# Order of requests and place of the layer norm scalars in a routing stage

### What does this kernel compute?

```python
def _layernorm(x, axis=-1, eps=1e-05):
    m = jnp.mean(x, axis=axis, keepdims=True)
    v = jnp.var(x, axis=axis, keepdims=True)
    return (x - m) / jnp.sqrt(v + eps)
...
        logits = xt @ gate_w + gate_b
        probs = jax.nn.softmax(logits, axis=-1)
        top_w, top_i = jax.lax.top_k(probs, K)
        ...
        pos_all = jnp.cumsum(oh, axis=0) - 1
        pos = jnp.take_along_axis(pos_all, flat_e[:, None], axis=1)[:, 0]
        valid = pos < C
        ...
        xe = jnp.zeros((E, C, D), x.dtype).at[flat_e, pos_d].add(x_rep, mode='drop')
        he = jax.nn.gelu(jnp.einsum('ecd,edf->ecf', xe, w1) + b1[:, None, :], approximate=False)
        ye = jnp.einsum('ecf,efd->ecd', he, w2) + b2[:, None, :]
...
    x = x + 0.5 * _L0_ffn_ref(_layernorm(x, axis=-1), ...)
    x = x + _L0_attn_ref(_layernorm(x, axis=-1), ...)
    x = x + 0.5 * _L0_ffn_ref(_layernorm(x, axis=-1), ...)
```

### What was edited?

The diff keeps four chunks of x in flight with a semaphore for each, in both mixtures, and requests the first four before the fills of the slots. In the first mixture (`mix is None`) the scalars of the layer norm go from GpSimd to VectorE, where 1/sqrt(v + eps) is made from a first guess on the bits and three Newton steps, 13 instructions per chunk. The hardware loops over the chunks are written out on ScalarE, VectorE and GpSimd, in both mixtures.

```diff
-        x_loaded = [sem("x_loaded0"), sem("x_loaded1")]
+        XA = 4
+        x_loaded = [sem(f"x_loaded{i}") for i in range(XA)]
...
-                per = -(-len(fills) // (NCH - 1))
-                fill_with = {c: fills[(c - 1) * per:c * per] for c in range(1, NCH)}
+                per = -(-(len(fills) - 5) // (NCH - 3))
+                fill_with = {c: fills[5 + (c - 3) * per:5 + (c - 2) * per] for c in range(3, NCH)}
+                fill_with[2] = fills[:5]
...
-            def steps(fori, step):
-
-                last = NCH // 2 - (1 if mix is None else 2)
-                for par in range(2):
-                    step(par, 0, par)
-                with fori(1, last) as j:
-                    for par in range(2):
-                        step(2 * j + par, j, par)
-                for c in range(2 * last, NCH):
+            def steps(step):
+
+                for c in range(NCH):
                     step(c, c // 2, c % 2)
...
-                    for c in range(NCH):
-                        j, par = c // 2, c % 2
-                        if mix is not None:
-                            if c >= 2:
-                                sp.wait_ge(r_seen, c - 1)
-                            sp.dma_start(R[:, c * CT:(c + 1) * CT, :], r_v[c]).then_inc(r_loaded[par], 16)
+                    def load_x(c):
+                        if c >= XA:
+                            own_wait(sp, spare_s, x_seen, c - XA + 1)
+                        sp.dma_start(X[:, c * CT:(c + 1) * CT, :], x_v[c]).then_inc(x_loaded[c % XA], 16)
+
+                    def load_r(c):
                         if c >= 2:
-                            sp.wait_ge(x_seen, c - 1)
-                        sp.dma_start(X[:, c * CT:(c + 1) * CT, :], x_v[c]).then_inc(x_loaded[par], 16)
-                        if c == 0:
...
-                        if f == 0 and c > 0:
-                            if c == 1:
-                                sp.wait_ge(zeros_ready, 3)
+                            own_wait(sp, spare_s, r_seen, c - 1)
+                        sp.dma_start(R[:, c * CT:(c + 1) * CT, :], r_v[c]).then_inc(r_loaded[c % 2], 16)
+
+                    if mix is not None:
+                        load_r(0)
+                    load_x(0)
+                    sp.dma_start(gate_w[:], w["gate_w"]).then_inc(gw_loaded, 16)
+                    sp.dma_start(gate_b[:], w["gate_b"].partition_broadcast(P)).then_inc(gb_loaded, 16)
+                    if mix is not None:
+                        sp.dma_start(nw_b[:], nw.partition_broadcast(P)).then_inc(nwb_loaded, 16)
+                        sp.dma_start(nb_b[:], nb.partition_broadcast(P)).then_inc(nwb_loaded, 16)
+                        load_r(1)
+                    for c in range(1, XA):
+                        load_x(c)
+                    if f == 0:
+                        sp.wait_ge(zeros_ready, 3)
+                    for c in range(2, NCH):
+                        if f == 0:
                             for dst, z, src, filled in fill_with[c]:
                                 sp.dma_start(dst[z], src[:]).then_inc(filled, 16)
+                        if mix is not None:
+                            load_r(c)
+                        if c + 2 >= XA and c + 2 < NCH:
+                            load_x(c + 2)
...
+                    def token_scalars(c, j, par):
+
+
+                        if not (isinstance(j, int) and j == 0):
+                            own_wait(dve, spare_d, xn_ready, c - 1)
+                        own_wait(dve, spare_d, mv_done, c + 1)
+                        ch = Chain(dve, newton, NEWTON_STEPS * c)
+                        ve, y, q = var_eps[:, par], rstd[:, par], ysq[:, par]
+                        ch.step(v.tensor_scalar(ve, mv[:, par, :, 1], EPS, None, ALU.add))
+                        ch.wait()
+                        ch.step(v.tensor_scalar(half_bits[:, par], ve.bitcast(I32), 1, None, ALU.arith_shift_right))
+                        ch.wait()
+                        ch.step(v.tensor_scalar(guess[:, par], half_bits[:, par], -1.0, float(0x5f3759df),
+                                                ALU.mult, ALU.add))
+                        ch.wait()
+                        for it in range(3):
+                            src = guess[:, par].bitcast(F32) if it == 0 else y
+                            ch.step(v.tensor_tensor(q, src, src, ALU.mult))
+                            ch.wait()
+                            ch.step(v.scalar_tensor_tensor(q, q, -0.5, ve, ALU.mult, ALU.mult))
+                            ch.wait()
+                            ch.step(v.scalar_tensor_tensor(y, q, 1.5, src, ALU.add, ALU.mult))
+                            ch.wait()
+                        ch.step(v.scalar_tensor_tensor(nmr[:, par], mv[:, par, :, 0], -1.0, y, ALU.mult, ALU.mult))
+                        assert ch.n == NEWTON_STEPS
+                        ch.wait()
+                        dve.sem_inc(pool_ln, 4)
...
                     def mix_and_statistics(c, j, par):
-                        own_wait(dve, spare_d, x_loaded[par], 16 * j + 16)
+                        own_wait(dve, spare_d, x_loaded[c % XA], 16 * (c // XA) + 16)
...
-                        statistics(X, stats, mv, x_stats, mv_done, pool_ln, c, j, par)
+                        statistics(X, stats, mv, x_stats, mv_done, None if mix is None else pool_ln, c, j, par)
                         dve.sem_inc(x_seen, 1)
+                        if mix is None:
+                            token_scalars(c, j, par)
...
                 @block.gpsimd
...
-                        if within(c, 2):
+                        if mix is not None and within(c, 2):
                             token_scalars(c + 2, j + 1, par)
...
-                    token_scalars(0, 0, 0)
-                    if mix is not None:
+                        token_scalars(0, 0, 0)
                         residual_scalars(2, 1, 0)
-                    token_scalars(1, 0, 1)
-                    steps(pool.Fori, step)
+                        token_scalars(1, 0, 1)
+                    steps(step)
```

More of the change, by code:

```diff
@@ L138, in emit_moe @@
         pool_rln = sem("pool_rln")
+        newton = sem("newton")
         zeros_ready = sem("zeros_ready")
@@ L208, in emit_moe @@
             neg_mean = sb1("neg_mean", [P, 2, CT])
+            half_bits = sb1("half_bits", [P, 2, CT], I32)
+            guess = sb1("guess", [P, 2, CT], I32)
+            ysq = sb1("ysq", [P, 2, CT])
+            NEWTON_STEPS = 13
             if f == 0:
@@ L253, in _ @@
                 def _(sp):
-                    for c in range(NCH):
-                        j, par = c // 2, c % 2
-                        if mix is not None:
-                            if c >= 2:
-                                sp.wait_ge(r_seen, c - 1)
-                            sp.dma_start(R[:, c * CT:(c + 1) * CT, :], r_v[c]).then_inc(r_loaded[par], 16)
-                        if c >= 2:
-                            sp.wait_ge(x_seen, c - 1)
-                        sp.dma_start(X[:, c * CT:(c + 1) * CT, :], x_v[c]).then_inc(x_loaded[par], 16)
-                        if c == 0:
-                            sp.dma_start(gate_w[:], w["gate_w"]).then_inc(gw_loaded, 16)
-                            sp.dma_start(gate_b[:], w["gate_b"].partition_broadcast(P)).then_inc(gb_loaded, 16)
-                            if mix is not None:
-                                sp.dma_start(nw_b[:], nw.partition_broadcast(P)).then_inc(nwb_loaded, 16)
-                                sp.dma_start(nb_b[:], nb.partition_broadcast(P)).then_inc(nwb_loaded, 16)
-                        if f == 0 and c > 0:
-                            if c == 1:
-                                sp.wait_ge(zeros_ready, 3)
@@ L333, in _ @@
                     normalise(0, 0)
-                    steps(act.Fori, step)
+                    steps(step)
                 @block.tensor
@@ L381, in statistics @@
                     def statistics(src, st, dst, st_done, done, used, c, j, par):
-                        if not (isinstance(j, int) and j == 0):
+                        if used is not None and not (isinstance(j, int) and j == 0):
                             own_wait(dve, spare_d, used, 4 * c - 4)
@@ L493, in _ @@
                     mix_and_statistics(1, 0, 1)
-                    steps(dve.Fori, step)
+                    steps(step)
                 @block.gpsimd
```

### What did one profiled run look like?

How to read it: one execution, slowest core, us unless ns; L and a number is a source line. 1 busy time by engine, 2 the same in 40 slices (tenths; PEclk the granted TensorE clock), 3 DMA queues, 4 the chain that set the end, 5 groups by cost and what they waited for, 6 DMA issues and landing times. The chain is left out here.

```text
span 3474.1 us, 33220 instructions
## 1 busy us (share of the span) xinstructions
PE 2332.5 (67%) x8048; PEld 1232.2 (35%) x8048; DVE 2433.9 (70%) x3010; ACT 1577.0 (45%) x2388; POOL 2263.6 (65%) x1461
## 2 busy tenths in 40 slices
PE   2219996157878877877867877867767622259991
PEld 1217775023323323323323323323323212147771
DVE  4511111669999999999999999999999966511114
ACT  2213232365565565565565565565565423213230
POOL 4755665257777777777777777777677637745661
PEclk9999998578989989988989988989989965579995
DMA  8513333635444444444444444444444423023335
GB/s 291 178 56 97 97 106 85 177 100 151 146 132 151 145 136 151 144 135 149 143 131 147 146 136 150 144 136 149 142 139 144 139 88 104 26 69 104 97 99 151
DMA packets 402282, 452.47 MB, mean 130 GB/s; under 512 B 47588, under 2 KB 253088, under 8 KB 399968
## 3 DMA queue, kind: packets, MB, share of 16 engines
q1 hardware_dynamic: 361632, 420.75, 39.5%
q0 software_dynamic: 30720, 24.63, 2.6%
q10 hardware_dynamic: 9856, 6.29, 0.6%
HBM read 375.18 MB, written 88.83 MB: 134 GB/s over the span
## 5 line engine op out<-in xcount | busy, mean ns | idle before, releaser
L1330 POOL TENSOR_TENSOR Hst<-Hst,Cb 128x1024 f32<-128x1024 f32 x512 | 1201.4, 2354 | 555.8 <-DVE Hst L1272 551.6
L1423 PE MATMUL Y_a<-Hst,ident 128*128 128x512 f32 x2048 | 1080.9, 669 | 453.9 <-POOL Hst L1330 453.4
L1272 DVE TENSOR_TENSOR_SCAN Hst<-dA,DBX 128x1024 f32<-128x1024 f32 x512 | 1170.5, 2286 | 56.7
L1423 PEld LDWEIGHTS Y_a<-Hst,ident 128*128 128x128 f32 x2048 | 408.4, 210 | 1088.8 <-POOL Hst L1330 695.5
L1193 ACT ACTIVATE dA<-dt,lt 128x511 f32<-128x511 f32 x1024 | 656.5, 710 | 37.4 <-DVE Hst L1272 19.3
L1265 DVE TENSOR_TENSOR DBX<-DTX,Bb 128x1024 f32<-128x1024 f32 x512 | 629.0, 1229 | 19.5 <-DVE Hst L1272 0.5
L731 POOL DMA_INDIRECT y_rows<-ye,rows_out x320 | 392.8, 1228 | 305.8 <-DVE ye L712 224.6
L681 ACT ACTIVATE hT<-H,b 128x615 f32<-128x615 f32 x256 | 197.7, 773 | 437.8 <-PE H L656 437.6
L530 POOL DMA_INDIRECT xe_slots<-xn,sidx x256 | 258.0, 1008 | 110.2 <-issue 108.9
L666 PE MATMUL Y<-w,hT 128*128 128x128 f32 (+1 forms) x2560 | 301.6, 277 | 27.4 <-ACT hT L681 27.4
L656 PE MATMUL H<-xeT,w 128*128 128x512 f32 (+1 forms) x1024 | 300.3, 445 | 8.2 <-ACT hT L681 6.2
(11 more groups left out here) (133 smaller groups left out, 2288.7 us busy)
## 6 DMA issues: line engine op xcount, KB each, us to landing
Bb<-bc_rows SPq DMA_DIRECT2D x512, 256.0 KB, 3.8
Cb<-bc_rows SPq DMA_DIRECT2D x512, 256.0 KB, 3.4
w<-in_w SPq DMA_DIRECT2D x128, 256.0 KB, 2.9
xe_slots<-empty SPq DMA_DIRECT2D x10, 1983.4 KB, 24.1
xe<-xe_slots SPq DMA_DIRECT2D x64, 258.0 KB
yk<-y_rows SPq DMA_DIRECT2D x32, 512.0 KB, 6.1
y_rows<-zeros SPq DMA_DIRECT2D x8, 1024.0 KB, 14.2
r_head<-r SPq DMA_DIRECT2D x32, 256.0 KB, 3.7
```

The costliest lines, as they stand in the source:

```text
L1272: v_.tensor_tensor_scan(H[:, n % RH].rearrange("p h t -> p (h t)"), dA[:, n % RA].rearrange("p h t -> p (h t)"), DBX[:].rearrange("p h t - ...
L1330: g_.tensor_tensor(H[:, n % RH], H[:, n % RH], Cb[:, s, :].unsqueeze(1).to_broadcast([P, EH, L]), ALU.mult).then_inc(h_times_c, 1)
L1423: ins = mm(Y[:, h, :], ident[:], H[:, n % RH, h, :], start=False, stop=(n == NST - 1))
```

### How long did it take before?

| what | us |
|---|---|
| median of 3 runs | 3477.27 |
| lowest and highest run | 3473.22, 3478.38 |
| the profiled execution | 3475.8 |
| its span | 3474.1 |
| busy: PE, PEld | 2332.5 (67%), 1232.2 (35%) |
| busy: DVE, ACT, POOL | 2433.9 (70%), 1577.0 (45%), 2263.6 (65%) |
| first routing stage: X requested, last scatter issued | 3.32, 238.90 |
| indirect scatters to the slots, POOL, both mixtures: busy (count) | 258.0 (256) |

### What did the forecast say?

The prediction took GpSimd's train of 128 scatters to end the first routing stage: 3477 - 17 (scalars moved) - 1 (fewer disturbed gaps) + 1 = 3460 us, range 3452 to 3469 us.

### Did it help?

About level: a run takes 0.40% less time than it did.

| kernel | median us (lowest to highest, runs) | ratio to the kernel before |
|---|---|---|
| before | 3477.24 (3473.22 to 3478.65, 7) | 1 |
| changed | 3461.65 (3458.81 to 3468.01, 7) | 0.9960 [0.9949, 0.9972] |

The change makes the kernel 15.6 us faster, 0.4%. The span of the profiled execution falls from 3474.1 to 3458.8 us.

A forecast was written before the change was run, and what follows sets the result against it.

The forecast's parts named there:

- The train sets the end of the stage: First routing stage: GpSimd's 128 indirect scatters, 186 us where about 163 us are needed, hold back the expert stage.
- the scalars cost it 17 us: First routing stage, GpSimd: five boundaries between chunks have 3.7 us where 0.3 us would do, 17 us saved.
- 1 us of disturbed gaps: Term of the sum: fewer disturbed gaps take another 1 us off the time.
- the sum: Whole kernel: 3477 - 17 - 1 (fewer disturbed gaps) + 1 = 3460 us.
- VectorE has room for 3 to 3.5 us more per chunk: First routing stage: 13 small steps per chunk fit in VectorE's 5.02 us wait for the logits.
- The early requests for x bring nothing: First routing stage: indices come well before 51.91 us, but the first scatter needs five fills, staying near 54 us.
- some 2 us: First routing stage: chunk 3 of x ahead of the fills adds some 2 us to their end near 52 us.
- The last stage gains nothing and may lose 1 to 2 us: Last stage: scalars stay on GpSimd, no gain; unrolled loops and reordered loads may cost 1 to 2 us.
- The rival: straight-line code stalls GpSimd in every chunk: Both routing stages: sixteen stalls of 1.5 us, 24 us, time 3484 us; slower given 0.03.
- One gap of 1.81 us: First routing stage, GpSimd's train: a short stall that the forecast said stays, along with contention.
- the end of the fills: First routing stage: three of five fills land before 38.70 us, so five end near 52 us.

### Why was the prediction right?

The main cause: GpSimd no longer makes the layer norm scalars of the first routing stage between its indirect scatters. The train of 128 scatters, which ends that stage, went from 184.69 to 167.12 us, 17.6 us less; it starts 2.2 us later, and the kernel is 15.6 us faster (3477.24 to 3461.65 us).

- *The train sets the end of the stage, and the scalars cost it 17 us, plus 1 us of disturbed gaps.* Right: 17.6 us. With the scalars moved, the loops written out and x requested as before, the kernel took 3461.11 us beside 3475.95 us, the whole gain. It is so close because the sum was made of whole gaps of the timeline (3.7 us at five borders against 0.3 us), not of the busy time of the scalars, which is 2.4 us of each 3.7.
- *VectorE has room for 3 to 3.5 us more per chunk, because it waits 5 us for the logits in each.* Right for what was added, which measured 2.6 us, though the reading was too wide: in the kernel before the wait is 5.0 to 8.2 us from the third turn on, and the first two turns have none. The room is not large: with 12 Newton steps in place of 3, some 5.4 us more per chunk, the kernel took 3469.24 us. Of the 9.4 us that the train then stood still at three borders, 3.4 us were for VectorE; 6.0 us were for ScalarE's copy, which waited until earlier scatters had landed, a wait that the forecast did not have.
- *The early requests for x bring nothing, because the first scatter waits for the fills of the slots; it stays near 54 us, give or take 3.* Right: 56.44 us, with the indices ready at 36.64 us and the last of the fills landed at 55.3 us. With the early requests alone the kernel took 3476.62 us beside 3475.95 us, and the indices lay ready for 17 us. That the fills and nothing else hold the first scatter is shown by changing only them: made from a tile of 128 partitions in place of 96 they brought the first scatter to 40.43 us and the time to 3445.74 us. The forecast's "some 2 us" for a chunk of x ahead of the fills holds too, as far as single profiles can tell: the last fill lands at 53.4 to 55.3 us in the four kernels with the early requests and 96 partitions, and at 51.2 to 53.1 us in the three with the old order.
- *The last stage gains nothing and may lose 1 to 2 us to unrolled loops and reordered loads.* It lost nothing: from that stage's start to the first scatter of results it took 281.69 us before and 279.70 us in the changed kernel, and 280.9 to 281.3 us in the other kernels that leave the place of that stage's scalars as it is. The untouched part between the stages varied as much, 2565.7 us before and 2567.9 us after; the two cancel in this pair of profiles.
- *The rival: straight-line code stalls GpSimd in every chunk, 3484 us.* It fell: with the loops written out and nothing else the kernel took 3474.84 us beside 3475.95 us, ratio 0.9999 [0.9990, 1.0008]. One gap of 1.81 us in the stage stays as it was.

The mechanism was right; that 3460 us came within 2 us of 3461.65 us is in part luck. The sum has no term for the 2.2 us by which the first scatter comes later, although the forecast names some 2 us for it, and it charges 1 us for a last stage that lost nothing.

What the forecast took as given was the end of the fills. It added up when they land from the rows and did not ask why about 10 MB take 43 us. That question was worth as much as the change itself: 15.9 us, against 15.6 us.

### What carries over to other kernels?

Where one engine's train of work ends a stage, price what is moved off it by the gaps that it opens in the train, waits included, and check that the engine that takes it has that room in each turn and ahead of the first one too: in the last stage the same move shortened the train by 12 us and gave more than half of it back by starting 6.6 us later, until the first three chunks were left where they were. When an input is asked for earlier and nothing happens, look for the second thing that the consumer waits for; here it was a constant fill. When a wait names an engine, look at what that engine waited for in its turn: one of the longest gaps here named ScalarE and was a transfer. A tile that only serves as the source of a fill is free in its shape, so lay it over all 128 partitions.

### What did the runs show of the hardware?

The rate of the fills, stores from SBUF, went with the number of partitions of their source, not with the number or size of the transfers: 264 to 286 GB/s from 80 partitions, 301 to 341 from 96, 408 to 436 from 128, between 20 and 36 us of the stage (all that the DMA engines moved, a load of x among it), with the busy share of the DMA engines at 0.93 to 1.11 in all of them. So a full busy share does not mean that the transfers run at full rate. With 96 partitions the fills also had a long end, with the rate down to 108 GB/s; with 128 there was none. How the rows of 96 partitions spread over the DMA engines to make that end was not tried.

While the DMA engines were full, scatters landed late. With 80 or 96 partitions and x requested early, ScalarE's copy into a buffer of rows waited for them until 134.69 to 142.95 us, and the train lost from 0.75 us in the changed kernel to 11.44 us at one border. What makes it 0.75 us in one execution and 11.44 us in another stays open.
